# A graph network kernel: 12 instead of 10 of every 56 gather columns on TensorE, with one-hots made two columns ahead

### What does this kernel compute?

```python
h = jnp.maximum(_layernorm(x), 0.0)
# attention (program layer 1)
e = leaky(s_src[src] + s_dst[dst]); m = segment_max(e, dst)
ex = exp(e - m[dst]); alpha = ex / segment_sum(ex, dst)[dst]
x = x + segment_sum(h[src] * alpha[:, None], dst)
...
# graph convolution, twice (program layers 3 and 4)
msgs = norm[:, None] * xw[row]          # row = src
out = segment_sum(msgs, col) + b        # col = dst
```

### Which lines change?

Each chunk of the three layers gets 12 columns from TensorE and 44 from GpSimd, where it was 10 and 46. Two shown rows and two one-hots are made ahead of the loop, and in the loop those of column q + 2. On TensorE `show` now stands behind `pick`. On VectorE `choose` is cut in two: first the product, then the one-hot of column q + 2, then the sum (`add_up`). The list of indices gets one more zero at its end.

```diff
-PICKS = 10
+PICKS = 12
 POOLED = JC - PICKS
...
-        high_of, low_of = rest_f[:, 0:NQ + 1], rest_f[:, NQ + 1:2 * NQ + 1]
+        high_of, low_of = rest_f[:, 0:NQ + 2], rest_f[:, NQ + 2:2 * NQ + 2]
...
                 for r in range(PICKS):
-                    show_diagonal(k, c * PICKS + r + 1, (r + 1) % 2)
+                    show_diagonal(k, c * PICKS + r + 2, r % 2)
...
             show_diagonal(1, 0, 0)
+            show_diagonal(1, 1, 1)
...
                 show(k, 0, 0)
+                show(k, 1, 1)
 
                 def body(i, b, c):
                     for r in range(PICKS):
-                        show(k, c * PICKS + r + 1, (r + 1) % 2)
                         pick(k, c * PICKS + r, r % 2)
+                        show(k, c * PICKS + r + 2, r % 2)
...
                    ).then_inc(sem(f"chosen{k}"), 1)
-                dve.wait_ge(sem(f"chosen{k}"), q + 1)
+                return line
+
+            def add_up(k, b, c, r, w, line):
+
+                dve.wait_ge(sem(f"chosen{k}"), c * PICKS + r + 1)
                 dve.tensor_reduce(zrow(b, table_w[k])[:, POOLED + r, 0:w], line.rearrange("p v w -> p w v"),
                                   AX.X, ALU.add).then_inc(sem(f"chosen_row{k}"), 1)
...
                 one_hot(k, 0, 0)
+                one_hot(k, 1, 1)
...
                     for r in range(PICKS):
-                        one_hot(k, c * PICKS + r + 1, (r + 1) % 2)
-                        choose(k, b, c, r, w)
+                        line = choose(k, b, c, r, w)
+                        one_hot(k, c * PICKS + r + 2, r % 2)
+                        add_up(k, b, c, r, w, line)
                         if r in slots and not (isinstance(c, int) and c == 0):
                             part(i if b == 1 else i - 1, 1 - b, c - 1, slots.index(r))
```

More of the change, by code:

```diff
@@ L770, in _ @@
             show_diagonal(3, 0, 0)
+            show_diagonal(3, 1, 1)
             chunks(act, lambda i, b, c: show_chunk(3, c))
@@ L787, in _ @@
             show_diagonal(4, 0, 0)
+            show_diagonal(4, 1, 1)
             chunks(act, lambda i, b, c: show_chunk(4, c))
@@ L1261, in prepare_picks @@
                 link(stt(r, t, -float(LOW), r, ALU.mult, ALU.add))
-                link(dve.memset(high_of[:, NQ:NQ + 1], 0.0))
+                link(dve.memset(high_of[:, NQ:NQ + 2], 0.0))
                 mark(dve.memset(ones, 1.0), "picks_ready", n)
```

### What did one profiled run look like?

One profiled execution on the slowest core, in us unless ns is written; L12 is line 12 of the kernel. 1 busy time (PEld: TensorE's weight loads), 2 busy tenths in 40 slices (PEclk: granted clock), 3 DMA queues, 4 the chain that ended last, 5 costly groups with the idle time before them and its releaser, 6 DMA issues.

```text
span 11587.8 us, 134976 instructions
## 1 busy us (share of the span) xinstructions
PE 7813.8 (67%) x40912; PEld 4336.1 (37%) x40912; DVE 7190.8 (62%) x12427; ACT 3470.4 (30%) x11176; POOL 8259.0 (71%) x8210
## 2 busy tenths in 40 slices
PE   2289999528888812666666666663877775877772
PEld 2245555314444401333333333331444442444441
DVE  9622332236666643999999999994555552655553
ACT  0034433200000003777777777770000001000000
POOL 6777777577777767767767676746777775777776
PEclk9966666569999956999999999996988885988886
DMA  3135444211111111111111111101111111111111
GB/s 126 16 51 69 62 61 61 36 21 32 31 31 32 34 36 23 24 31 24 30 25 29 26 24 31 24 19 29 30 30 30 30 30 27 30 30 30 30 30 27
DMA packets 909217, 402.55 MB, mean 35 GB/s; under 512 B 752361, under 2 KB 879606, under 8 KB 908525
## 3 DMA queue, kind: packets, MB, share of 16 engines
q1 hardware_dynamic: 658730, 269.24, 10.7%
q0 software_dynamic: 250048, 128.35, 7.8%
HBM read 227.06 MB, written 169.99 MB: 34 GB/s over the span
## 4 chain that ended last, share of the span: by engine, by line
POOL 51%; issue 22%; DVE 15%; PE 5%; ACT 5%; DMA 1%; DVEq 1%; ACTq 0%; POOLq 0%; SPq 0%
POOL zin L482 32%; POOL ea L482 6%; ACT prod L744 4%; POOL fetched L482 4%; DVE prod L1486 3%; DVE att L1496 3%; DVE fetched L1496 3%; PE psum L944 3%; POOL spread L487 3%; POOL dst_rows L482 2%; POOL att L482 2%; POOL qtemp L482 2%; DVE zout L1158 2%; DVE zin L1183 1%; PE psum L949 1%
## 5 line engine op out<-in xcount | busy, mean ns | idle before, releaser
L482 POOL DMA_INDIRECT zin<-table,idx x5432 | 5311.0, 978 | 1695.8 <-issue 1580.6
L887 PE MATMUL psum<-zin,dst_rows 128*128 128x448 bf16 (+1 forms) x17640 | 3715.2, 368 | 1016.9 <-DVE dst_rows L1278 1013.7
L887 PEld LDWEIGHTS psum<-zin,dst_rows 128*128 128x128 bf16 x17640 | 1743.4, 100 | 2728.1 <-DVE dst_rows L1278 1073.1
L944 PE MATMUL psum<-wz,tz 128*128 128x400 bf16 x6272 | 1484.1, 364 | 1131.6 <-DVE prod L1486 1126.9
L638 ACT ACTIVATE dst_rows<-ident,rest 128x128 f32<-128x128 f32 x843 | 337.9, 401 | 4179.4 <-PE psum L878 4179.4
L744 ACT ACTIVATE prod<-psum,hid 128x48 f32<-128x48 f32 x6272 | 1262.2, 391 | 100.8 <-PE psum L949 81.2
L944 PEld LDWEIGHTS psum<-wz,tz 128*128 128x128 bf16 x6272 | 597.6, 104 | 1750.0 <-DVE prod L1486 1262.6
L1486 DVE TENSOR_TENSOR prod<-psum,hid 128x768 f32<-128x768 f32 x1176 | 1082.5, 948 | 224.1 <-ACT hid L754 188.5
L1289 DVE TENSOR_TENSOR hid<-psum,dst_rows 128x448 f32<-128x448 f32 (+1 forms) x840 | 526.3, 627 | 982.7 <-PE psum L887 982.7
L605 ACT ACTIVATE tz<-psum 128x512 bf16<-128x512 bf16 (+4 forms) x1205 | 857.3, 759 | 755.7 <-PE psum L853 411.8
L1278 DVE TENSOR_TENSOR dst_rows<-psum,part_row 128x896 bf16<-128x896 f32 x843 | 909.2, 1078 | 16.7 <-DVE carry L1324 10.0
(11 more groups left out here) (268 smaller groups left out, 7762.3 us busy)
## 6 DMA issues: line engine op xcount, KB each, us to landing
rows<-zout SPq DMA_DIRECT2D x112, 896.0 KB, 3.9
zin<-table,idx POOLq DMA_INDIRECT x5432
rows<-zout SPq DMA_DIRECT2D x28, 952.0 KB, 3.9
spread<-ea SPq DMA_DIRECT2D x33, 784.0 KB
zin<-in_a SPq DMA_DIRECT2D x28, 896.0 KB, 10.7
zin<-spread SPq DMA_DIRECT2D x28, 896.0 KB, 16.8
dst_rows<-spread SPq DMA_DIRECT2D x28, 896.0 KB
ea<-table,src_idx POOLq DMA_INDIRECT x728
```

The source lines that it names most:

```text
L482: return pool.indirect_dma_start(out=dst, out_offset=None, in_=src, in_offset=bass.IndirectOffsetOnAxis(ap=index, axis=0))
L887: ins = pe.matmul(picked_p[odd][:, 0:n], hot_rows[odd][:, way, :], thirds(k)[third][:, way, :], start=(way == 0 and third == 0), stop=(way ...
L944: ins = pe.matmul(y[:, place[j], 1, 0:NB], rows_[1 + r], wz[q][:, NA + r * NB:NA + (r + 1) * NB], start=(r == 0 and q == 0), stop=(r == 1 ...
```

### What were the times without the change?

| | before |
|---|---|
| median of 3 runs | 11587.6 us (11581.78 to 11594.36) |
| profiled execution, its own time | 11589.63 us |
| span of the trace | 11587.8 us |
| GpSimd (POOL) busy | 8259.0 us, 71% |
| TensorE (PE) busy | 7813.8 us, 67% |
| VectorE (DVE) busy | 7190.8 us, 62% |
| ScalarE (ACT) busy | 3470.4 us, 30% |

### Faster or slower?

Run time went down by 1.8%.

The changed kernel takes 11366.14 us (median, 11351.2 to 11385.13); the kernel before, on the same chip, takes 11584.69 us. The ratio is 0.9816, 95% interval 0.9803 to 0.9829: 1.8% faster, 218.6 us by the medians. The forecast range began at 11365 us, so the median lies 1 us inside its lower end. The profiled execution has a span of 11374.2 us against 11587.8 us, 213.6 us less.

A forecast was written before the change was run, and what follows sets the result against it. The prediction took GpSimd's gathers to bound layers 1, 3 and 4. From 11587.6 us it took 210 us for fewer gathers and added 6 us for start-up and index work: 11384 us, 11365 to 11450 eight times in ten.

The forecast's parts named there:

- The gain: Layers 1, 3 and 4: two of 46 GpSimd gathers fewer save 2.5 us in each of 84 chunks, 210 us.
- Room for two more picks in layer 3: Layer 3: two more TensorE picks add 8.4 us, under VectorE's 12.13 us of waiting; some 4 us stay.
- Layer 1, and what the new order is for: Layer 1: two more picks overrun 57.4 us by about 1; one-hots two columns ahead give 52 to 54 against 54.9.
- the first pick after a wait takes 6.72 us ...; that stays: TensorE's first pick after a wait takes 6.72 us in place of 4.39, and would still do so after the change.
- The slower case: TensorE's granted clock falls with hardly any rest, every pick takes 6.72 us: 1950 us more, 13540 us; slower had chance 0.04.
- The 6 us of start-up and index work: Longer start-up, 12 columns before the first scan, and larger index work add 6 us to the whole kernel.

### Why was the prediction right, and where a step missed?

The main cause is GpSimd's row of indirect gathers. It sets the length of all three touched layers before and after the change, and each chunk has two gathers fewer. With two gathers a chunk put back and everything else of the change kept, the kernel took 11589 us, where the kernel before took 11590 us in the same comparison. The change as it stands took 11366 us against 11585 us.

- **The gain.** The forecast was two gathers fewer, at 1.248 us each, in each of 84 chunks: 210 us. The three layers got 70.4, 69.9 and 69.5 us shorter, 209.8 us in sum. The pace of the gathers stayed 1.248 us. What made this sum safe is that VectorE waited for the gathers in every chunk of the stretches read before (8 us in layer 1, 12 us in layer 3) while GpSimd waited for nothing. The Trainium skill, "DMA: Bandwidth & Descriptors", section "Anatomy of one DMA — SWDGE (gpsimd) path", puts the fixed cost of one DMA at about 2 us and most of it on waiting for the write to be confirmed. The trace is near that figure, with a median of 2.4 us from the issue of a gather to its landing (kernel after, 2300 to 4400 us). The next gather is issued after 1.248 us, so the landings overlap, and only the pace of issue counts.

- **Room for two more picks in layer 3.** The forecast was that two more picks take 8.4 us of a wait of 12.13 us and leave some 4. VectorE still waits 76.2 / 14 = 5.4 us a chunk, so the room was there, and what was left of it was somewhat larger than forecast.

- **Layer 1, and what the new order is for.** The forecast was that 12 picks in the old order would take about 1 us a chunk more than the 57.4 us of before, and that one-hots made two columns ahead bring them to 52 to 54 us, under GpSimd's 54.9. The second was seen: where nothing waits for gathers, the chunks of the new order follow every 53.26 us, and layer 1 gained 70.4 us. The first was seen in part. With 12 columns and the old order a chunk took 56.16 us, over GpSimd's 54.9, and GpSimd waited for it; but that is 1.2 us under the 57.4 us of before, and layer 1 still gained 31 us. The size of the miss, 2.2 us, fits the pick behind the wait, which took 6.72 us before and takes 4.39 us here, where VectorE no longer waits. The new order with 10 columns took 11576 us against 11590 (ratio 0.9981 to 1.0), 0.2% at most. So the two parts are not equal: the columns bring the gain, and the order keeps 39 us of it in one of the three layers, by one profiled execution of each kernel. The order has three parts (the one-hot two columns ahead, the sum put behind it on VectorE, the show put behind the pick on TensorE), and they were not tried apart.

- **A step that missed: "the first pick after a wait takes 6.72 us ...; that stays".** In layer 1 it did not stay: behind the waits of 1.4 to 1.65 us that are left, every pick takes 4.39 us. TensorE's granted clock over 800 us of layer 1 rose from 0.92 to 1.00, and TensorE waited for VectorE 12.2 us in that stretch, 1.6 us at most, where it had waited 141.5 us, up to 8.8 us at a time. In a chunk of layer 3 the pick after a wait took 5.71 us, after 2.77 us of rest. The Trainium skill, "TensorE: Matmul & The Clock Gate", section "HAM oscillation — how this bites in real kernels", says that waiting for a transfer between bursts of matmuls lets the engine fall back to its low clock; by that rule shorter waits give back clock, and these traces agree: before, waits of 7.3 to 8.8 us in layer 1 were followed by picks of 5.7 to 7.3 us. The forecast had some luck here. The slow pick is followed by the next after 6.78 us (3044.81 to 3051.59 us in the kernel before). Eleven picks 4.44 us apart and one such make 55.6 us, an estimate from these rows, and that is over GpSimd's 54.9 and over the forecast's own 52 to 54. The picks came out at 53.26 us because the slow one was gone, which the forecast did not have.

- **The slower case did not come.** It was a kernel of 13540 us, in which the granted clock falls as TensorE gets less rest, and every pick takes 6.72 us in place of 4.39. TensorE was busy 787.77 of 800 us in layer 1, and the clock was 1.00. The profile before spoke against this case: the slow pick stood behind a rest of 8.10 us, and the later picks of the same chunk, with little or no rest before them, took 4.39 us. The Trainium skill, "TensorE: Matmul & The Clock Gate", section "Wait — 56ns, not 53.3ns?", puts warm matmuls one behind the other at N / 2.4 GHz plus about 2.5 ns from start to start; for 21 matmuls of 476 columns that is 4.22 us, an estimate from that figure. The trace agrees, shown below.

- **The 6 us of start-up and index work: mis-sized.** They were not seen. Layer 1's gathers began 1.6 us earlier than before, and each layer got shorter by what its gathers account for (69.5 to 70.4 us, where 56 gathers of 1.248 us are 69.9). The measured gain (218.6 us by the medians, 213.6 us by the profiled spans) exceeds the forecast net of 204 us by this term and by scatter in parts that the change doesn't touch, 3.4 us of it in the stretch with layer 2.

A pick of the kernel after behind one of the waits that are left in layer 1 (start us, us, engine, line, operation, idle before):

```profile
3295.64 4.39 PE L890 MATMUL psum<-zin,dst_rows 128*128 128x476 bf16 x21 [1.50 <-DVE dst_rows L1282]
```

In the first chunks of layer 1 the chain of work that ended last runs through TensorE in the kernel after. Its pieces, start us, us, engine and line:

```profile
2534.61 4.22 PE psum L890 x21
2539.05 4.22 PE psum L890 x21
2543.49 4.22 PE psum L890 x21
```

A piece runs from the end of the show ahead of a pick to the end of the pick; the 4.38 us that the timeline gives for a pick hold 0.16 us of overlap with that show. From the start of a pick to the start of the show behind it also pass 4.22 us (3040.41 to 3044.63 us). The picks start 4.44 us apart, and the 0.22 us between the pieces is what the show of a coming column adds. Twelve picks are 53.3 us a chunk against 54.9 us of gathers. In the first ten chunks of layer 1, where GpSimd's gathers are up to 17.5 us ahead of VectorE, a chunk does take 53.26 us; when this lead is used up, VectorE waits for the gathers again, and a chunk takes 54.9 us. The end of the layer is set by the gathers all the same, as GpSimd issued them all but without a pause: in the whole layer it waited for its indices 0.9 us. That the chain follows TensorE for long stretches (PE's share of it is 12% of the span, 5% before) shows how near the two are. A column more on TensorE would make 57.7 us there against 53.7 on GpSimd, an estimate from these rows that was not run.

### What carries over to other kernels?

Where two engines feed one buffer, price a shift of work between them by the engine that nobody makes wait: units taken off times its pace, as long as the other stays under it in every stage. The wait at the point where the two meet tells how much the other can still take, and it has to be read for each stage: layer 3 had 12 us a chunk and would have taken the two columns in either order, layer 1 had 8 us and, for its full gain, needed the waits of 0.44 us for one-hots removed. Work made one step further ahead is worth next to nothing while something else bounds (ratio 0.999 alone, 0.9981 to 1.0), and shows its worth only beside the change that brings its engine to the bound.

### What was not expected of the hardware?

Giving TensorE a fifth more work in each chunk made each of its picks in layer 1 no slower and the one after the wait faster (4.39 us behind the waits of 1.4 to 1.65 us that are left, 5.7 to 7.3 us behind the waits of 7.3 to 8.8 us before). Busy time in 800 us went from 658.45 to 787.77 us, and the granted clock from 0.92 to 1.00 (in layer 3 from 0.89 to 0.97). Layer 1, 2900 to 3700 us, before and after: the stretch, its length, busy us and instructions of PE, PEld, DVE, ACT and POOL, the granted clock, share and GB/s of DMA.

```profile
2900.00:3700.00 800.00, 658.45 (x3200) 331.85 (x3199) 518.07 (x1024) 58.43 (x153) 604.67 (x642) 0.92 0.17 32
...
2900.00:3700.00 800.00, 787.77 (x4076) 413.00 (x4075) 609.26 (x1180) 74.17 (x192) 604.80 (x641) 1.00 0.17 32
```

The matmuls recorded in that stretch rose by more than the busy time did, from 3200 to 4076 (27% against 20%): a matmul took less time on the mean, which is what picks at the higher clock would do.
